# First grouped attention loop: six of eight values products as three fp32r products of split tiles

### What is the reference?

```python
q = (x @ wq.T).reshape(b, l, NH, HD)
k = (x @ wk.T).reshape(b, l, NKV, HD)
v = (x @ wv.T).reshape(b, l, NKV, HD)
...
k_full = jnp.concatenate([k_sel, k[0]], axis=0)
v_full = jnp.concatenate([v_sel, v[0]], axis=0)
...
scores = jnp.einsum('bhld,bhtd->bhlt', qh, k_full) / math.sqrt(HD)
attn = jax.nn.softmax(scores, axis=-1)
out = jnp.einsum('bhlt,bhtd->bhld', attn, v_full)
...
return out @ wo.T
```

### Which lines change?

In the first grouped loop the products of pairs 0, 1, 2, 4, 6 and 7 of each group are made of split tiles: high of `V` by high of `PT`, high by low, and low by high, 18 fp32r matmuls in place of 6 native ones. ScalarE copies `PT` to `PTh` (rounded to fp32r) at the head of step 2p+6, before that step's exponential, and VectorE subtracts to get `PTl` after that step's maximum. `PTh` has one buffer; `PTl` lies in the same place as the two buffers of `PT`, so the low part overwrites it. `V` is split into `Vh` and `Vl` once a group, beside the plain copy that pairs 3 and 5 use. The second loop has no split pairs. A few semaphores are merged elsewhere to make room for two new ones (`hi_part`, `lo_part`), with the same order of work.

```diff
...
@@ -369,6 +372,8 @@
         WQl.append(r("WQl1", [P, KC, HD], F32R))
         KVraw = r("KVraw", [P, 12, 2 * HD])
         V = r("V", [P, 12, HD])
+        Vh = r("Vh", [P, 6, HD], F32R)
+        Vl = r("Vl", [P, 6, HD], F32R)
         WOraw = r("WOraw", [P, 2, D])
         WOh = [r(f"WOh{i}", [P, D], F32R) for i in range(REP)]
         WOl = [r(f"WOl{i}", [P, D], F32R) for i in range(REP)]
...
@@ -377,7 +382,9 @@
         sqk = r("sqk", [P, 2, HD])
         PR = r("PR", [P, 4, KEYS])
         PD = r("PD", [P, 4, KEYS])
+        PTl = at("PTl", [P, 2, KT6, 2 * P], F32R, r.end)
         PT = r("PT", [P, 2, KT6, 2 * P])
+        PTh = r("PTh", [P, KT6, 2 * P], F32R)
         assert r.end <= top, r.end
 
         rotA = sq[:, 0:256].rearrange("p (t d) -> p t d", t=4)
...
@@ -607,10 +613,12 @@
 
 
         A4 = attention(0, False, OwnSems(sem, "a4", False), a["wq1"], a["wkv1"], a["wo1"],
-                       2, 6, 2, (14, 2, 4, 10), (9, 11), XTh, XTl, cols4, wk4)
+                       2, 6, 2, (14, 2, 4, 10), (9, 11), XTh, XTl, cols4, wk4,
+                       (0, 1, 2, 4, 6, 7), 0, 6)
 
         A5 = attention(NKV, True, OwnSems(sem, "a5", True), a["wq2"], a["wkv2"], a["wo2"],
-                       12, 12, 4, (12, 1, 4, 8), (7, 9, 10, 10, 11, 12), XCh, XCl, cols5, wk5)
+                       12, 12, 4, (12, 1, 4, 8), (7, 9, 10, 10, 11, 12), XCh, XCl, cols5, wk5,
+                       (), 7 * NKV, 4)
 
 
         LN1, LNQ, LNF, LN4, LN5, LN6 = range(6)
...
@@ -769,6 +777,18 @@
             if t < LAG and present(kind, -1):
                 step(g - 1, NQT + t - LAG)
 
+        def parts(A, G):
+
+            n = len(A.halves) + 1 if A.halves else 0
+            return A.halves_before + n * (G - A.g0)
+
+        def halved(kind, A, step, g, t):
+
+            for j, p in enumerate(A.halves):
+                s = 2 * p + LAG + 1
+                if s % NQT == t and present(kind, -(s // NQT)):
+                    step(g - s // NQT, j, p)
+
         def by_token(x, b):
 
             return x[:, b * 256:(b + 1) * 256].rearrange("p (t j c) -> p t j c", t=2, c=4)
...
@@ -782,7 +802,7 @@
             own = (A.first_proj, A.n_tiles, KVraw[:, A.first_proj:A.n_tiles, HD:2 * HD])
             if A.normed:
                 return [own]
-            return [(0, A.first_proj, Vsel[:, :, bass.ds(g * HD, HD)]), own]
+            return [own, (0, A.first_proj, Vsel[:, :, bass.ds(g * HD, HD)])]
 
         def attn_pe(pe, A):
             s, o, plan = A.s, A.o, A.plan
...
@@ -858,12 +878,20 @@
                 elif what == "pv":
                     h, b = i // 2, i % 2
                     pe.wait_ge(s.v_copied, G + 1)
-                    pe.wait_ge(s.m_turned, NQT * G + 2 * i + 2)
+                    if i in A.halves:
+                        pe.wait_ge(s.lo_part, parts(A, G) + A.halves.index(i) + 2)
+                    else:
+                        pe.wait_ge(s.m_turned, NQT * G + 2 * i + 2)
                     bank_free(kind, u, g)
                     base = KT6 * b if A.n_tiles > KT6 else 0
-                    for k in range(KT6):
-                        ins = pe.matmul(m[:, 0:2 * P], V[:, base + k, :], PT[:, i % 2, k, :],
-                                        start=(k == 0), stop=(k == KT6 - 1))
+                    if i in A.halves:
+                        ins = three(pe, m[:, 0:2 * P],
+                                    [(Vh[:, base + k, :], Vl[:, base + k, :], PTh[:, k, :],
+                                      PTl[:, i % 2, k, :]) for k in range(KT6)])
+                    else:
+                        for k in range(KT6):
+                            ins = pe.matmul(m[:, 0:2 * P], V[:, base + k, :], PT[:, i % 2, k, :],
+                                            start=(k == 0), stop=(k == KT6 - 1))
                     ins.then_inc(s.pv_done, 1)
                 else:
                     if i == 0:
...
@@ -926,6 +954,8 @@
                     if i == 0:
 
                         wait(act, s.v_copied, G)
+                        if A.halves and kind != "pro":
+                            act.wait_ge(s.lo_part, parts(A, G - 1) + 1)
                         wait(act, o.ktr_done, A.n_ktr * (G - A.g0))
                     k = A.first_proj + plan.per * i
                     act.activation(KVraw[:, k:k + plan.per, :],
...
@@ -959,11 +989,27 @@
                     act.activation(dst, src, ACT.Exp, bias=negm[:, t % 4:t % 4 + 1],
                                    accum_out=lsum[:, t % 4:t % 4 + 1]).then_inc(s.exp_done, 1)
 
+            def values_high(g):
+
+                wait(act, s.pv_done, 8 * (g - 1) + A.halves[-1] + 1)
+                act.wait_ge(o.kv_raw, A.n_kv * (g + 1 - A.g0))
+                for lo, hi, src in values(A, g):
+                    ins = act.activation(Vh[:, lo:hi, :], src, ACT.Copy)
+                ins.then_inc(s.hi_part, 1)
+
+            def high(g, j, p):
+
+                act.wait_ge(s.m_turned, NQT * g + 2 * p + 2)
+                wait(act, s.pv_done, 8 * g + A.halves[j - 1] + 1 - (0 if j else 8))
+                act.activation(PTh[:, :, :], PT[:, p % 2, :, :], ACT.Copy).then_inc(s.hi_part, 1)
+
             def body(kind, g):
                 own = kind in ("first", "mid", "last")
                 for t in range(NQT):
                     for u in plan.early[t]:
                         item(kind, u, g)
+                    if own and A.halves and t == A.vh_step:
+                        values_high(g)
                     if own and t == VSTEP:
 
                         wait(act, s.pv_done, 8 * g)
...
@@ -971,6 +1017,8 @@
                         for lo, hi, src in values(A, g):
                             ins = act.activation(V[:, lo:hi, :], src, ACT.Copy)
                         ins.then_inc(s.v_copied, 1)
+                    if kind != "pro":
+                        halved(kind, A, high, g, t)
                     if own:
                         exps(g, t)
                     if kind == "epi":
...
@@ -1070,6 +1118,20 @@
                             PD[:, t % 4, :].rearrange("p (c k i) -> p c k i", c=4, i=32))\
                     .then_inc(s.m_turned, 1)
 
+            def values_low(g):
+
+                v.wait_ge(s.hi_part, parts(A, g) + 1)
+                for lo, hi, src in values(A, g):
+                    ins = v.tensor_tensor(Vl[:, lo:hi, :], src, Vh[:, lo:hi, :].bitcast(F32),
+                                          ALU.subtract)
+                ins.then_inc(s.lo_part, 1)
+
+            def low_part(g, j, p):
+
+                v.wait_ge(s.hi_part, parts(A, g) + j + 2)
+                v.tensor_tensor(PTl[:, p % 2, :, :], PT[:, p % 2, :, :], PTh[:, :, :].bitcast(F32),
+                                ALU.subtract).then_inc(s.lo_part, 1)
+
             def body(kind, g):
                 own = kind in ("first", "mid", "last")
                 for t in range(NQT):
...
@@ -1090,6 +1152,10 @@
                         recip(g, t - 1)
                     if own:
                         maxes(g, t)
+                    if own and A.halves and t == A.vh_step + VL_LATER:
+                        values_low(g)
+                    if kind != "pro":
+                        halved(kind, A, low_part, g, t)
                     for u in plan.early[t]:
                         item(kind, u, g)
                     if kind == "epi":
...
```

More of the change, by code:

```diff
@@ L94, in __init__ @@
         self.pv_done = sem("a_pv_done")
+        self.hi_part = sem("a_hi_part")
+        self.lo_part = sem("a_lo_part")
         self.o_hi = sem("a_o_hi")
@@ L140 @@
 VSTEP = 6
+VL_LATER = 0
 WO_STEPS = (5, 6, 6, 8)
@@ L428, in build @@
         ln_st = sem("ln_st")
-        ln_var = sem("ln_var")
         ln_rstd = sem("ln_rstd")
@@ L510, in build @@
         g_done = sem("g_done")
-        gt_raw = sem("gt_raw")
         gt_done = sem("gt_done")
@@ L525, in attention @@
         def attention(g0, normed, own, wq, wkv, wo, n_kv_tiles, n_tiles, n_ktr, q_steps, kv_steps,
-                      xh, xl, q_cols, wcol):
+                      xh, xl, q_cols, wcol, halves, halves_before, vh_step):
             A = Attention()
@@ L535, in attention @@
             A.xh, A.xl, A.q_cols, A.wcol = xh, xl, q_cols, wcol
+            A.halves, A.halves_before, A.vh_step = halves, halves_before, vh_step
             return A
@@ L678, in norm_stats @@
             v.bn_stats(stats[:, t, :], X[:, t, :]).then_inc(ln_st, 1)
-            v.wait_ge(ln_st, 2 * n - 1)
+            v.wait_ge(ln_st, 3 * n - 2)
             v.bn_aggr(mv[:, t, :], stats[:, t, :]).then_inc(ln_st, 1)
-            v.wait_ge(ln_st, 2 * n)
-            v.tensor_scalar(var[:, t:t + 1], mv[:, t, 1:2], LN_EPS, None, ALU.add).then_inc(ln_var, 1)
+            v.wait_ge(ln_st, 3 * n - 1)
+            v.tensor_scalar(var[:, t:t + 1], mv[:, t, 1:2], LN_EPS, None, ALU.add).then_inc(ln_st, 1)
         def normalise(v, stage, t, done):
@@ L692, in norm_pool @@
             for t in range(NT):
```

(8 more changed lines are left out.)

### What does the profiler show before the change?

How to read it: one execution, slowest core, us unless ns; L and a number is a source line. 1 busy time by engine, 2 the same in 40 slices (tenths; PEclk the granted TensorE clock), 3 DMA queues, 4 the chain that set the end, 5 groups by cost and what they waited for, 6 DMA issues and landing times.

```text
span 1520.6 us, 25748 instructions
## 1 busy us (share of the span) xinstructions
PE 1415.3 (93%) x7713; PEld 1213.0 (80%) x7720; DVE 933.1 (61%) x1842; ACT 597.9 (39%) x1305; POOL 790.5 (52%) x871
## 2 busy tenths in 40 slices
PE   6787789899999999999978999999999999999958
PEld 5555687678888888888767888889898989898846
DVE  6687785556665656656563565655556464646544
ACT  4884561433333433334223443433334343424311
POOL 3912443756556655564364574646464554636330
PEclk9998899999999999999999999999999999999979
DMA  4100451677777867778731665654647474736640
GB/s 159 49 1 15 145 180 58 216 253 232 249 223 251 260 218 248 225 250 256 249 122 64 207 213 163 200 186 153 218 143 235 130 248 131 244 128 215 196 137 28
DMA packets 200462, 269.85 MB, mean 177 GB/s; under 512 B 12594, under 2 KB 144050, under 8 KB 199890
## 3 DMA queue, kind: packets, MB, share of 16 engines
q1 hardware_dynamic: 200402, 269.12, 55.0%
HBM read 167.36 MB, written 101.71 MB: 177 GB/s over the span
## 4 chain that ended last, share of the span: by engine, by line
PE 78%; DVE 8%; issue 5%; ACT 4%; DMA 3%; POOL 2%; ACTq 0%; another core or an unknown queue 0%; POOLq 0%; SPq 0%; DVEq 0%
PE bank L865 20%; PE bank L749 17%; PE bank L750 16%; PE bank L751 16%; PE bank L1896 3%; PE bank L1923 2%; PE bank L839 2%; ACT P L1578 1%; DMA moved<-PR 1%; DVE negm L1048 1%; DMA PD<-moved 1%; PE bank L1805 1%; POOL PR L1179 1%; PE bank L1830 1%; DVE XN L687 1%
## 5 line engine op out<-in xcount | busy, mean ns | idle before, releaser
L1179 POOL TENSOR_SCALAR PR<-PR,lrec 128x768 f32<-128x768 f32 x256 | 233.1, 911 | 442.0 <-DVE lrec L1061 439.2
L865 PE MATMUL bank<-PT,V 128*128 128x256 f32 x1536 | 360.6, 385 | 23.9 <-issue 23.3
L865 PEld LDWEIGHTS bank<-PT,V 128*128 128x128 f32 x1536 | 288.1, 194 | 61.8 <-issue 26.1
L1069 DVE STREAM_TRANSPOSE PT<-PD 128x768 f32<-128x768 f32 x256 | 248.4, 971 | 47.4 <-DMA PD<-moved 45.2
L955 ACT ACTIVATE PR<-bank,nmx,qsc 128x768 f32<-128x768 f32 x128 | 127.1, 993 | 292.0 <-DVE nmx L1053 292.0
L959 ACT ACTIVATE PR<-bank,negm 128x768 f32<-128x768 f32 x128 | 115.5, 902 | 252.1 <-DVE negm L1056 250.4
L749 PE MATMUL bank<-KTh,qTh 128*128 128x512 f32 (+1 forms) x512 | 186.2, 364 | 14.3 <-ACT PR L955 5.4
L750 PE MATMUL bank<-KTl,qTh 128*128 128x512 f32 (+1 forms) x512 | 173.2, 338 | 0.0
L751 PE MATMUL bank<-KTh,qTl 128*128 128x512 f32 (+1 forms) x512 | 172.8, 337 | 0.0
L1056 DVE TENSOR_REDUCE negm<-bank 128x1 f32<-128x768 f32 x128 | 121.3, 947 | 29.9 <-PE bank L751 27.7
L1048 DVE TENSOR_REDUCE negm<-bank 128x1 f32<-128x768 f32 x128 | 120.7, 943 | 14.7 <-PE bank L751 14.5
(11 more groups left out here) (255 smaller groups left out, 2961.6 us busy)
## 6 DMA issues: line engine op xcount, KB each, us to landing
moved<-PR SPq DMA_DIRECT2D x256, 384.0 KB, 2.9
PD<-moved SPq DMA_DIRECT2D x256, 384.0 KB, 3.6
WQraw<-in_wq SPq DMA_DIRECT2D x64, 256.0 KB, 3.8
WOraw<-in_wo SPq DMA_DIRECT2D x64, 256.0 KB, 4.2
WKVraw<-in_wkv SPq DMA_DIRECT2D x16, 512.0 KB, 4.4
GUraw<-in_gu SPq DMA_DIRECT2D x8, 896.0 KB, 5.3
WDraw<-in_wd SPq DMA_DIRECT2D x7, 512.0 KB, 3.3
C2raw<-in_ctx SPq DMA_DIRECT2D x1, 2048.0 KB, 10.8
```

What stands on the lines that cost most here:

```text
L865: ins = pe.matmul(m[:, 0:2 * P], V[:, base + k, :], PT[:, i % 2, k, :], start=(k == 0), stop=(k == KT6 - 1))
L1069: v.transpose(dst.rearrange("p k (c j) -> p c k j", c=4), PD[:, t % 4, :].rearrange("p (c k i) -> p c k i", c=4, i=32))\
L1179: pool.tensor_scalar(PR[:, t % 4, :], PR[:, t % 4, :], lrec[:, t % 4:t % 4 + 1], 1.0, ALU.mult, ALU.mult).then_inc(s.pn, 1)
```

### How long did it take before?

| | |
|---|---|
| median of three runs | 1525.2 us (1522.95 to 1530.1) |
| profiled execution, its own time | 1522.36 us |
| its span in the profile, mean granted clock | 1520.6 us, 0.975 |
| TensorE matmul busy | 1415.3 us (93%) |
| TensorE weight load busy | 1213.0 us (80%) |
| VectorE busy | 933.1 us (61%) |
| ScalarE busy | 597.9 us (39%) |
| GpSimd busy | 790.5 us (52%) |
| DMA | 269.85 MB, mean 177 GB/s |

### What was expected?

TensorE was taken to bound the first grouped loop (busy 432.4 of 437 us). Terms of -22, +8 and +3 gave -11 us, from 1525.2 to 1514 us, less 2: predicted 1512 us, range 1502 to 1524.

### Faster or slower?

The kernel now needs 0.69% more time.

The changed kernel takes 1535.3 us (median of four runs, 1533.49 to 1537.47) against 1524.72 us before (median of four, 1522.95 to 1530.1); the ratio is 1.0069, 95% interval 1.005 to 1.0089. It is slower by about 10.6 us, where 1512 us was forecast.

What follows compares the result with a forecast made beforehand.

Steps and rivals of the forecast that it cites:

- The gain on TensorE: First grouped loop: split products take 2.14 us instead of about 2.60, saving 0.46 us a pair, 22 us, all on the path.
- The sizes of copy and subtraction: For each split pair: ScalarE's copy at most 1.49 us, VectorE's subtraction 1.8 to 2.6 us, 2.1 on average.
- near 90%: VectorE's share in the first grouped loop: 13.5 us a group added to about 40, in a group of about 59.7 us.
- the charge for what the preparation makes TensorE wait: First grouped loop: 8 us for waits around the native pairs plus about 3 us at the last pairs.
- 8 us inside the groups: Short steps around native pairs: VectorE's queue falls behind, a values product or score banks wait, 1 us a group.
- 3 us at the last pairs: Loop's last pairs: nothing behind them, so copy and subtraction show there once, about 3 us.
- The 2 us taken off the forecast: Taken from 1514 us because the charge for the waits seemed more likely too high than too low.
- the same room: Low part after a score maximum: one projection (2.75 us) and one score step (1.04 us) of TensorE to hide behind.
- The rival that was named: First grouped loop: VectorE's order binds, subtractions near 2.6 us late for every pair by over 0.5 us; about 1532 us; slower 0.09.

### Why was the prediction wrong?

The main cause first: the fp32r products do save about 20 us, but each of them now needs a copy of 1.5 us on ScalarE and a subtraction of 1.7 to 2.8 us on VectorE between the turned pair and the product, and this subtraction also keeps GpSimd out of its work while it runs. TensorE gives back nearly the whole gain inside the groups, at two places, and pays another 12 us at the loop's two ends. With the preparation left out, the split products reading one fixed tile instead, the kernel took 1507.4 us against 1526.8 before it in the same set; the change itself takes 1535.3 us.

- **The gain on TensorE was forecast at 22 us, and that nearly held.** A split product takes 2.16 us in place of 2.60 us, 48 times. The products alone made the kernel 19.5 us faster.

- **The sizes of copy and subtraction held.** 1.48 us and a mean of 2.14 us (ScalarE and VectorE), 1.49 and 2.1 forecast. VectorE went to 368.1 us of 437 (84%), where near 90% was forecast.

- **The step that failed is the charge for what the preparation makes TensorE wait: 8 us inside the groups and 3 us at the last pairs forecast, 11 us in all, against about 28 us measured** (the kernel with the products alone and the whole change). The 2 us taken off the forecast because this charge seemed too high went the wrong way as well. The charge has two parts, and both were too small.

- **Inside the groups: 1 us a group forecast, about 2.6 us measured.** Six middle groups are 16.4 us shorter with the products alone and 1.05 us with the whole change, so 15.3 us are lost in six groups, and TensorE's weight loads idle there for 13.5 us more than in the kernel before. The forecast gave every low part the same room, one projection and one score step, and took VectorE's share as the measure. Two places in the fixed order have less room, and VectorE's load is not what makes them tight.

The first is pair 7, whose product comes at step 5. VectorE's and ScalarE's rows in the change:

```profile
532.56 0.98 DVE L1117 STREAM_TRANSPOSE PT<-PD 128x768 f32<-128x768 f32 x1 [1.30 <-DMA PD<-moved]
...
535.09 2.26 DVE L1132 TENSOR_TENSOR PTl<-PT,PTh 128x1536 fp32r<-128x1536 f32 x1 [0.32 <-ACT PTh L1004]
```

```profile
533.57 1.49 ACT L1004 ACTIVATE PTh<-PT 128x1536 fp32r<-128x1536 f32 x1 [1.01 <-DVE PT L1117]
```

```profile
537.48 0.38 PE L757 MATMUL bank<-PTh,Vh 128*128 128x256 f32 x1 [1.15 <-DVE PTl L1132]
```

VectorE has idled 1.30 us for the DMA before it can turn the pair at 532.56. Then turn, copy and subtraction run one behind another until 537.35, and TensorE, done with its scores, stands until 537.48. For a native product the pair would be ready after the first of these three. In the kernel before, VectorE idles for the DMA at the same place:

```profile
527.35 0.98 DVE L1069 STREAM_TRANSPOSE PT<-PD 128x768 f32<-128x768 f32 x1 [1.43 <-DMA PD<-moved]
```

So this pair starts late with VectorE's smaller load too. When the product did not wait for the subtraction, all else being done, the kernel took 1522.7 us instead of 1535.3.

The second is pair 4, which never makes its own product late. GpSimd scales the next group's two key tiles at that time. Its rows in the kernel before and in the change (two instructions each):

```profile
509.38 0.90 POOL L1172 TENSOR_TENSOR KVraw<-KVraw,cs 128x128 f32<-128x128 f32 x2
```

```profile
513.92 2.38 POOL L1238 TENSOR_TENSOR KVraw<-KVraw,cs 128x128 f32<-128x128 f32 x2
```

and VectorE's subtraction beside the latter, with the transposes of the keys on TensorE that need it:

```profile
513.16 2.40 DVE L1132 TENSOR_TENSOR PTl<-PT,PTh 128x1536 fp32r<-128x1536 f32 x1
```

```profile
516.43 0.54 PE L875 MATMUL bank<-ident,KVraw 128*128 128x128 f32 x3 [0.70 <-POOL KVraw L1238]
```

The scaling takes 1.5 us longer because it can't go on until the subtraction has ended at 515.56. The page of the Trainium skill "SBUF — State Buffer", section "SBUF: two separate sides", says that a VectorE operation with two SBUF inputs and a GpSimd operation that reads SBUF exclude each other for the whole instruction, whichever started first; this case's traces agree, with the lengths told further down. With no wait for the low part, but all subtractions done, TensorE still waited 6.7 us for this scaling in six groups; there the instruction held was the row scaling ahead of it (2.41 to 2.49 us instead of 0.91), and the key scaling began late.

That the two places together are the cause inside the groups is shown by taking out just them: with pairs 4 and 7 native the kernel took 1521.1 us, with pairs 1 and 2 native, the same count of split pairs, 1534.1 us; the kernel before took 1525.3 us beside both. Of these 13 us 7.4 lie in the six middle groups and 2.4 in the drain, in one profiled execution each. VectorE does the same work in both and is the busier one in the faster kernel.

- **At the ends of the loop 3 us were forecast, all in the drain; the two ends are 11.7 us longer than before the change.** Against the products alone, whose gain these stretches should have too, the head is 4.8 us and the drain 7.7 us longer. The forecast had no charge for the head but that of its one group. There the first pair has nothing in front of it: TensorE stood for 5.5 us before its first split product, and the product then ran at half rate. The windows before, and after, of 288 to 300 us:

```profile
288.00:294.00 6.00, 4.78 (x24) 3.88 (x23) 4.10 (x7) 2.26 (x5) 5.09 (x6) 1.00 0.75 257
294.00:300.00 6.00, 6.00 (x37) 5.43 (x36) 4.09 (x8) 1.77 (x3) 4.25 (x5) 1.00 1.00 321
```

```profile
288.00:294.00 6.00, 0.57 (x4) 0.31 (x3) 5.82 (x7) 3.21 (x6) 5.73 (x5) 0.66 0.78 264
294.00:300.00 6.00, 5.95 (x25) 5.69 (x26) 3.07 (x6) 2.72 (x4) 2.21 (x3) 0.50 0.67 197
```

TensorE is busy for 0.57 of 6 us, the granted clock falls to 0.50 of full speed (1.2 of 2.4 GHz), and its matmuls of 256 columns start every 0.21 us instead of 0.12, so that one product takes 3.98 us instead of 2.16. In the drain, 6.2 us longer, the same happens for each of the last pairs: 0.57 granted at 780 to 790 us, where it was 1.00, and idle times of 4.2, 6.2 and 3.7 us ahead of the last split products where the kernel before had 5.1, 0.7 and 1.3 us ahead of its last three. Copy, subtraction and product of one pair run in line there, and the last copy begins only at 787.16, when the product begun at 782.66 has freed the single buffer of the high part. With the first group's early pairs and the last group native the kernel took 1522.0 us, 13.3 less than with the change everywhere; by the profiles about 9 us of this lie in head and drain.

- **The rival that was named, a VectorE bound by its order at 2.6 us a subtraction for every pair, gave the right side and nearly the time (1532 us) for the wrong reason.** Most subtractions were shorter than that (median 2.07 us), and the products of five of the six pairs of a middle group waited 0.3 us or less. The link between a subtraction and GpSimd stood in that sentence, but only as something that stretches VectorE; what mattered was the other direction.

What stays open: pairs 4 and 7 were only made native together, so no run gives the price of either alone. In the profile of the change TensorE's weight loads idle 8.2 us ahead of products and 7.4 us ahead of the key transposes in the six groups (2.1 us there before), but the two are not independent: without the wait for the low part the matmuls' wait for the keys grew from 4.2 to 6.7 us. Moving the key scaling to a place without a subtraction, a second buffer for the high part, and pairs 0, 1, 2 and 6 split in the middle groups only were not tried.

### What carries over to other kernels?

A preparation put on a less busy engine is paid for in latency at the place with the least slack: before splitting an operand, go through the fixed order pair by pair, from the DMA that brings the tile to the product, and leave native the pairs whose room is shorter than copy plus subtraction, and those at the loop's ends, where TensorE idles and its clock falls as well. Then look at what GpSimd does while a VectorE operation with two SBUF inputs runs, because its small operations can be on the critical path a step later. Count the gain as what is left after both: here four well-placed pairs made the kernel 0.3% faster, and six pairs made it 0.7% slower.

### What did the runs show of the hardware?

In these traces VectorE's subtraction, which has two inputs in SBUF, and GpSimd's operations wait for each other's end, whichever began first. In the middle groups of the changed kernel a subtraction of 128x1536 took 1.75 to 1.80 us wherever no GpSimd operation was running when it began, or one that ended within 0.1 us. Begun about 0.1 us after the start of a 1.29 us subtraction of GpSimd it took 2.82 us, thus waited 1.07 us. And a GpSimd operation that began under it ended only behind it:

```profile
L1238 POOL TENSOR_TENSOR KVraw<-KVraw,cs x16: 457/466/1966, 267.1 to 704.6; 128x128 f32<-128x128 f32 x16
```

The median is 466 ns, the longest 1966 ns, which is 1.5 us more. With pairs 4 and 7 native, so that no subtraction runs beside it, the same sixteen took at most 480 ns:

```profile
L1238 POOL TENSOR_TENSOR KVraw<-KVraw,cs x16: 461/470/480, 267.3 to 695.7; 128x128 f32<-128x128 f32 x16
```

The extra 32.5 us of GpSimd's busy time in the loop come from operations held in this way, such as the key scaling itself and the first half of the query weights' split (in the middle groups a mean of 992 ns instead of 623), and the profile shows them as work, not as a wait.
